# Expert input rows gathered through an inverse permutation made by TensorE, in place of a scatter of all node rows

## The diff under test

`routed_x`, its zero fill and the 50 scatters go. The normalized rows are stored in node order (`rows_x`) by five DMAs while the gate is still at work. From `place_x` VectorE makes for each of the 50 columns a one-hot of the slot within its tile, multiplied by the node's number, and a one-hot of the tile; TensorE multiplies the two and sums over the 50 columns in one bank of PSUM, which gives the node number of each of the 58 x 128 slots (zero for an empty slot). GpSimd then gathers the rows of one expert tile at a time into four buffers. The eight bit steps of the edge features run after expert rounds 1 to 8, the column tiles after those, and TensorE's loop over the rounds is unrolled.

```diff
     table0 = nc.dram_tensor("relation_table", (NT * P * NR, D), F32, kind="Internal").ap()
     table1 = nc.dram_tensor("gat_table", (NT * P, ROW), F32, kind="Internal").ap()
     sorted0 = nc.dram_tensor("sorted_edges", (P * T + P * EC, 2), I32, kind="Internal").ap()
-    routed_x = nc.dram_tensor("routed_nodes", (TE * P, D), F32, kind="Internal").ap()
+    rows_x = nc.dram_tensor("node_rows", (NT * P, D), F32, kind="Internal").ap()
     routed_y = nc.dram_tensor("routed_outputs", (TE * P, D), F32, kind="Internal").ap()
     cols_t = nc.dram_tensor("column_rows", (T, P), BF16, kind="Internal").ap()
 
...
         W12 = sb("W12", [P, NT, 2])
         D12 = sb("D12", [P, 2, NT])
         place_x = sb("place_x", [P, 2, NT], I32)
+        idx_x = idx0[:, 0:TE]
         expert_row = sb("expert_row", [1, TE + 2], I32)
 
         stats = sb("stats", [P, NT, 6])
...
         hot = wk(9280, 2 * NX * NT).rearrange("p (k e t) -> p k e t", k=2, e=NX)
         hot_sum = wk(10080, NX * NT)
         hot_count = wk(10280, NX * NT)
+        inv_i = [wk(10480 + a * 2 * NT, 2 * NT).bitcast(I32).rearrange("p (k t) -> p k t", k=2) for a in range(2)]
+        inv_slot, inv_tile = [wk(10480 + a * 2 * NT, 2 * NT).rearrange("p (k t) -> p k t", k=2) for a in (2, 3)]
+        inv_id = wk(10480 + 8 * NT, NT)
+        inv_toh = wk(5120, 2 * NT * TE).rearrange("p (c t) -> p c t", t=TE)
+        inv_soh = [wk(8192 + a * P, P) for a in range(4)]
         b1_b = wk(0, NX * H0)
-        xt = [wk(6400 + b * D, D) for b in range(2)]
+        xt = [wk(4096 + b * D, D) for b in range(XR)]
         xT = [wk(6912 + b * D, D) for b in range(2)]
         hp = [wk(7424 + b * H0, H0) for b in range(2)]
         hT = [wk(8448 + b * H0, H0) for b in range(2)]
...
                 store_table0(i * 2, 0)
                 store_table0(i * 2 + 1, 1)
             store_table0(NT - 1, 0)
-            with sp.Fori(0, TE // 2) as q:
-                sp.dma_start(routed_x[ds(q * (2 * P), 2 * P), :].rearrange("(p r) d -> p (r d)", r=2),
-                             wk(10816, 2 * D)).then_inc(rx_zero, 16)
             for b in range(2):
                 sp.wait_ge(sc_done[b], 16 * SC * scatters)
             sp.dma_start(sorted_sb[:, :, :], sorted0[0:P * T, :].rearrange("(p t) w -> p t w", t=T)).then_inc(sorted_in, 16)
...
                          col_T[:, 0:whole * P].rearrange("p (c s) -> p c s", s=P)).then_inc(cols_out, 16)
             sp.dma_start(cols_t[whole * P:T, :], col_T[0:T - whole * P, whole * P:(whole + 1) * P]
                          ).then_inc(cols_out, 16)
-            sp.wait_ge(rx_in, 16 * 2 * NT)
+            for g in range(NG):
+                sp.wait_ge(xn_ok, g + 1)
+                sp.dma_start(rows_x[g * GC:(g + 1) * GC, :].rearrange("(t p) d -> p t d", p=P),
+                             XN3[:, g * GT:(g + 1) * GT, :]).then_inc(xn_out, 16)
+            sp.wait_ge(xn_out, 16 * NG)
+            sp.wait_ge(xn_tr, NG)
             sp.dma_start(b1_b, b10.rearrange("e h -> (e h)").unsqueeze(0).to_broadcast([P, NX * H0])).then_inc(bias_in, 16)
-            for b in range(2):
-                sp.dma_start(xt[b], routed_x[b * P:(b + 1) * P, :]).then_inc(xt_in[b], 16)
 
             def store_outputs(i, b):
                 sp.wait_ge(ye_ok, i + 1)
                 sp.dma_start(routed_y[ds(i * P, P), :], ys[b]).then_inc(ys_out[b], 16)
 
-            def load_and_store(j, first):
+            with sp.Fori(0, ER) as j:
                 for b in range(2):
-                    sp.wait_ge(xt_tr, j * 2 + (b + 1))
-                    sp.dma_start(xt[b], routed_x[ds(j * (2 * P) + (b + 2) * P, P), :]).then_inc(xt_in[b], 16)
-                    if not first:
-                        store_outputs(j * 2 + (b - 2), b)
-
-            load_and_store(0, True)
-            with sp.Fori(1, ER - 1) as j:
-                load_and_store(j, False)
-            for i in range(TE - 4, TE):
-                store_outputs(i, i % 2)
+                    store_outputs(j * 2 + b, b)
 
             sp.wait_ge(l2_mm, TE)
             for e in range(NX):
...
             for b in range(2):
                 pool.wait_ge(t_out[b], RB + stores[b])
             pool.wait_ge(order_ok, 1)
-            pool.wait_ge(rx_zero, 16 * (TE // 2))
             for i in range(rounds4):
                 gathers(idx0, table0, G, g_used, 1, i, g_in, 2)
             for b in range(BUF):
                 pool.wait_ge(g_used[b], LEAD + rounds4)
 
 
-            pool.wait_ge(xn_ok, NG)
-            pool.wait_ge(place_ok, 1)
-            for t in range(NT):
-                for k in range(2):
-                    pool.indirect_dma_start(routed_x, bass.IndirectOffsetOnAxis(ap=place_x[:, k, t:t + 1], axis=0),
-                                            XN_all[:, t * D:(t + 1) * D], None).then_inc(rx_in, 16)
+            pool.wait_ge(xn_out, 16 * NG)
+            pool.wait_ge(inv_ok, 1)
+            for i in range(TE):
+                if i >= XR:
+                    pool.wait_ge(xt_tr, i - XR + 1)
+                pool.indirect_dma_start(xt[i % XR], None, rows_x,
+                                        bass.IndirectOffsetOnAxis(ap=idx_x[:, i:i + 1], axis=0)
+                                        ).then_inc(xt_in[i % XR], 16)
 
             for b in range(2):
                 pool.wait_ge(ys_out[b], 16 * ER)
...
                     pe.wait_ge(lg_ok, LEAD + g - 1)
                     gate_logits(0)
             totals_mm(3)
+            for c in range(2 * NT):
+                pe.wait_ge(inv_oh, c + 1)
+                pe.matmul(bank[7][:, 0:TE], inv_soh[c % 4], inv_toh[:, c, :], start=(c == 0),
+                          stop=(c == 2 * NT - 1)).then_inc(inv_mm, 1)
 
 
             e_regs = [pe.alloc_register(f"pe_e{k}") for k in range(3)]
 
-            def turn_nodes(i, b, at):
-                pe.wait_ge(xt_in[b], at)
+            def turn_nodes(i, b):
+                pe.wait_ge(xt_in[i % XR], 16 * (i // XR + 1))
 
                 wait_from(pe, xT_ok, i - 1)
                 for k in range(KD):
-                    tr = pe.transpose(bank[6 + b][:, k * P:(k + 1) * P], xt[b][:, k * P:(k + 1) * P], ident[:, :])
+                    tr = pe.transpose(bank[6 + b][:, k * P:(k + 1) * P], xt[i % XR][:, k * P:(k + 1) * P], ident[:, :])
                 tr.then_inc(xt_tr, 1)
 
             def first_layer(i, b, e):
...
                 for b in range(2):
                     i = j * 2 + b
                     if not last:
-                        turn_nodes(i + 2, b, j * 16 + 32)
+                        turn_nodes(i + 2, b)
                     turn_hidden(i, b)
                     if b == 0 or not last:
                         first_layer(i + 1, 1 - b, es[b + 1])
...
             pe.matmul(bank[5][:, 0:T], ones[0:1, :], bucket_f0, start=True, stop=True).then_inc(brow_step, 1)
             pe.wait_ge(w0_in, 16 * 2 * NX)
             for b in range(2):
-                turn_nodes(b, b, 16)
+                turn_nodes(b, b)
             pe.load(e_regs, expert_row[0:1, 0:3])
             first_layer(0, 0, pe.snap(e_regs[0], min_val=0, max_val=NX - 1))
             expert_round(0, False)
-            with pe.Fori(1, ER - 1) as j:
+            for j in range(1, ER - 1):
                 expert_round(j, False)
             expert_round(ER - 1, True)
 
...
                 step.settle()
                 last = dve.tensor_scalar(place_x[:, k, :], hot_sum[:, k * NT:(k + 1) * NT], -1.0, 0.0,
                                          ALU.add, ALU.max)
-            last.then_inc(place_ok, 1)
+            step.done(last)
+            step.settle()
+
+            dve.wait_ge(xn_out, 16 * NG)
+            step.done(dve.tensor_scalar(inv_i[0], place_x[:, :, :], P - 1, None, ALU.bitwise_and))
+            step.done(dve.tensor_scalar(inv_i[1], place_x[:, :, :], 7, None, ALU.logical_shift_right))
+            step.done(dve.tensor_scalar(inv_id, iota_b[:, :], float(P), node_id[:, 0:1], ALU.mult, ALU.add))
+            step.settle()
+            step.done(dve.tensor_copy(inv_slot, inv_i[0]))
+            step.done(dve.tensor_copy(inv_tile, inv_i[1]))
+            step.settle()
+            step.done(dve.tensor_tensor(inv_toh, iota_tile[:, 0:TE].unsqueeze(1).to_broadcast([P, 2 * NT, TE]),
+                                        inv_tile.rearrange("p k t -> p (k t)").unsqueeze(2)
+                                        .to_broadcast([P, 2 * NT, TE]), ALU.is_equal))
+            step.settle()
+            for c in range(2 * NT):
+                if c >= 4:
+                    dve.wait_ge(inv_mm, c - 3)
+                dve.tensor_scalar(inv_soh[c % 4], iota_p[:, :], inv_slot[:, c // NT, c % NT:c % NT + 1],
+                                  inv_id[:, c % NT:c % NT + 1], ALU.is_equal, ALU.mult).then_inc(inv_oh, 1)
+            dve.wait_ge(inv_mm, 2 * NT)
+            dve.tensor_copy(idx_x[:, :], bank[7][:, 0:TE]).then_inc(inv_ok, 1)
             bucket_of_tiles(TE, NX, work[0:1, 9280:9280 + TE * (NX - 1)], work[0:1, 9700:9700 + TE],
```

(34 more changed lines are left out.)

## What the kernel has to compute

```python
x = x + _L0_gnn_ref(_layernorm(x), ...)
# _L0_ffn_ref on _layernorm(x):
xn = (x - mu) * jax.lax.rsqrt(var + EPS) * gamma + beta
logits = jnp.einsum('bsd,de->bse', xn, Wr) + br
top_vals, top_idx = jax.lax.top_k(logits, K)            # K = 2
w = jax.nn.softmax(top_vals, axis=-1)
for e in range(E):                                      # E = 8
    h = jax.nn.gelu(jnp.einsum('bsd,dh->bsh', xn, W1[e]) + b1[e], approximate=False)   # 256 -> 512
    y_e = jnp.einsum('bsh,hd->bsd', h, W2[e]) + b2[e]                                  # 512 -> 256
    y = y + y_e * w_full[..., e, None]
...
x = x + _L1_gnn_ref(_layernorm(x), edge_index, ...)
x = x + _L1_ffn_ref(_layernorm(x)[None], ...)[0]
```

## Baseline

| What | us |
|---|---|
| Time, median of three | 2987.82 |
| Profiled execution, its own time | 2984.21 |
| Its span in the trace | 2982.4 |
| Busy: TensorE / VectorE / ScalarE / GpSimd | 2261.9 / 1897.5 / 1049.0 / 1411.3 |
| From one expert tile's output store to the one after next (L502, 1380.21 and 1388.76) | 8.55 |
| VectorE's last instruction ahead of the expert rounds (L1856), its start | 1128.50 |
| One scatter of node rows (L636), GpSimd | 0.96 when nothing disturbs it |
| Four one-hots 128x128 f32 on VectorE (L1669, a row at 987.08) | 1.11 |
| One-hots of 5408 elements a partition on VectorE (L1896) | 5.78 |
| Indirect gather of a tile (L603), from issue to landing | 2.8 |

### Profiler output for the unedited kernel

How to read it: one execution, slowest core, us unless ns; L and a number is a source line. 1 busy time by engine, 2 the same in 40 slices (tenths; PEclk the granted TensorE clock), 3 DMA queues, 4 the chain that set the end, 5 groups by cost and what they waited for, 6 DMA issues and landing times.

```text
span 2982.4 us, 47591 instructions
## 1 busy us (share of the span) xinstructions
PE 2261.9 (76%) x12729; PEld 1525.7 (51%) x12730; DVE 1897.5 (64%) x4278; ACT 1049.0 (35%) x2084; POOL 1411.3 (47%) x1533
## 2 busy tenths in 40 slices
PE   0098977777767341999468886888888889999998
PEld 0043433333333241666356664566666567777776
DVE  3979988888888771444549997777777642212212
ACT  0076644444444210222366662111111133433433
POOL 1377757666766325000668885777777600000000
PEclk9999989999999755999765555988888899999999
DMA  2056014443333302211621111333333400000000
GB/s 64 0 231 225 1 30 155 136 127 92 97 93 93 49 21 107 63 60 62 189 75 46 48 46 43 102 104 103 102 103 102 91 1 9 0 9 9 0 9 8
DMA packets 119191, 216.50 MB, mean 73 GB/s; under 512 B 31051, under 2 KB 79841, under 8 KB 115681
## 3 DMA queue, kind: packets, MB, share of 16 engines
q0 software_dynamic: 51904, 123.31, 15.2%
q1 hardware_dynamic: 67232, 92.62, 9.3%
HBM read 160.58 MB, written 55.26 MB: 72 GB/s over the span
## 4 chain that ended last, share of the span: by engine, by line
PE 31%; POOL 24%; DVE 22%; issue 14%; DVEq 4%; DMA 3%; ACT 1%; SPq 1%; POOLq 0%; ACTq 0%
POOL arena L603 13%; PE banks L924 12%; PE banks L952 6%; DVE work L1561 5%; POOL arena L651 5%; DVE X L1682 4%; PE banks L877 4%; PE banks L862 3%; DVE work L1560 2%; POOL routed_nodes L636 2%; DVE work L1669 2%; POOL arena L661 2%; PE banks L766 1%; DVE work L1513 1%; POOL work L644 1%
## 5 line engine op out<-in xcount | busy, mean ns | idle before, releaser
L603 POOL DMA_INDIRECT work<-relation_table,idx x416 | 397.9, 957 | 190.3 <-issue 137.0
L779 PE MATMUL banks<-work 128*128 128x416 f16 x1624 | 356.8, 357 | 167.3 <-DVE work L1561 155.3
L603 POOL DMA_INDIRECT arena<-gat_table,idx x416 | 413.5, 994 | 146.0 <-issue 126.0
L1073 PE MATMUL banks<-arena 128*128 128x260 f32 x832 | 307.3, 496 | 85.7 <-DVE work L2086 84.0
L779 PEld LDWEIGHTS banks<-work 128*128 128x128 f16 x1624 | 125.9, 100 | 391.0 <-DVE work L1561 258.0
L1956 DVE SCALAR_TENSOR_TENSOR X<-banks,wf,X 128x256 f32 (+1 forms) x200 | 88.9, 480 | 350.0 <-PE banks L952 350.0
L1209 ACT ACTIVATE work<-iota_tile,early 128x416 f16<-128x416 f16 x280 | 177.4, 634 | 379.1 <-PE banks L779 369.0
L615 POOL DMA_INDIRECT sorted_edges<-early x224 | 225.8, 1008 | 178.1 <-DVE early L1537 107.6
L1561 DVE SCALAR_TENSOR_TENSOR work<-banks,early 128x256 f16<-128x256 f32 (+1 forms) x560 | 309.5, 592 | 0.7 <-PE banks L779 0.6
L1295 ACT ACTIVATE arena<-banks,bn_t,bn_s 128x320 f32<-128x320 f32 x320 | 196.3, 616 | 311.9 <-PE banks L924 311.7
L1073 PEld LDWEIGHTS banks<-arena 128*128 128x128 f32 x832 | 164.3, 230 | 198.1 <-DVE work L2086 131.1
(11 more groups left out here) (307 smaller groups left out, 3834.7 us busy)
## 6 DMA issues: line engine op xcount, KB each, us to landing
relation_table<-work SPq DMA_DIRECT2D x25, 1024.0 KB, 3.9
work<-column_rows SPq DMA_DIRECT2D x104, 128.0 KB, 2.9
arena<-in_L_ffn_W_dram SPq DMA_DIRECT2D x16, 512.0 KB, 4.7
routed_nodes<-work SPq DMA_DIRECT2D x29, 256.0 KB
work<-routed_nodes SPq DMA_DIRECT2D x58, 128.0 KB, 2.0
routed_outputs<-work SPq DMA_DIRECT2D x58, 128.0 KB, 1.7
work<-relation_table,idx POOLq DMA_INDIRECT x416, 2.8
arena<-gat_table,idx POOLq DMA_INDIRECT x416, 2.8
```

What stands on the lines that cost most here:

```text
L603: pool.indirect_dma_start(dest[c][u], None, table, bass.IndirectOffsetOnAxis(ap=idx[:, at:at + 1], axis=0)).then_inc(arrived[c], 16)
L779: mm = pe.matmul(bank[at + f][:, 0:T], slot_oh[u][:, f * P:(f + 1) * P], tile_oh[u], start=(first and u == 0), stop=(last and u == 3))
L1073: pe.matmul(bank[u][:, 0:AGG], S2[b][:, u, :], G2[b][:, u, :], start=True, stop=True).then_inc(acc2_mm[b], 1)
```

## Timing with the edit

New time over old: 0.9941, so faster.

The changed kernel takes 2968.57 us (median of four, 2966.86 to 2969.18) against 2987.59 us (2985.67 to 2989.76): the ratio is 0.9941, with an interval of 0.9929 to 0.9953, so 19.0 us faster.

A forecast was written before the change was run, and what follows sets the result against it. A serial chain of slots, 50 scatters and read-back was taken to bound the kernel where the change acts, TensorE the expert rounds after it. 2987.8 - 52 + 14 - 3 = 2947 us, range 2933 to 2964.

The forecast's parts named there:

- the large term: Chain from slots to first expert bias addition: taking scatters, their landing and read-back off it starts the rounds 52 us earlier.
- Start of the rounds 52 us earlier: Ahead of the expert rounds: first bias addition at about 1130 us in place of 1181.96, with the 50 scatters gone.
- The mis-sized term: Inverse permutation after the slots: 50 one-hot and matmul pairs at about 0.35 us, 17.5 us; 22 us in all with copy.
- The bit steps of the edge features return 12 us, 1.5 us a round: First expert rounds: eight 2.3 us VectorE steps moved in delay the hidden-layer copy, which had 0.8 us to spare.
- The column tiles (three more VectorE instructions) return 2 us: Expert rounds: column tiles, moved there from ahead of them, give back 2 us of the gain.
- Unrolling TensorE's loop saves 3 us: Expert rounds: the unrolled TensorE loop may save 3 us.
- the way to a slower kernel that the forecast feared most: Late unrolled code costs each of 58 tiles 1 us; permutation matmul pairs wait 1.2 us each: slightly above 3040 us; slower 0.03.

## Looking back

### Why the prediction was wrong

The forecast was 2947 us, in a range of 2933 to 2964; the kernel took 2968.57. The direction was right, and the large term nearly. The main cause of the measured gain is that 50 indirect scatters, their landing and the read-back are off the chain: from the slots to the first bias addition of the experts 88.5 us became 41.1, a gain of 47.4. Of this 26.0 us belong to the inverse permutation and the gather, and 21.4 to VectorE's work for the edge features, which had to leave this stretch, as the run with that work put back in its old place shows (62.5 us). The gain of 47.4 shrank to 19 in all: 18.9 us were returned in the expert rounds, where that work had been put, and 9.4 in the attention sums, for which the forecast had no term.

- **Start of the rounds 52 us earlier: the mechanism held, measured 47.4.** The mis-sized term is the inverse permutation: 26.2 us to the indices, where the forecast had 22. It read "20 records in 4.08 us" as 20 matmuls of 0.20 us, took this to double at a low clock, and went on with 0.35 us a pair. Those records belong to 10 fp32 matmuls, two records each, and the granted clock around them was 0.50 already, so a matmul took 0.41 us as it stood. The 50 new matmuls made 100 records in 21.59 us, 0.43 us each, at a granted clock of 0.50; the forecast had 17.5 us. That it missed by 4 us only is luck: half a matmul was taken for one, and the low clock, which was in the 0.20 us already, was added again. TensorE is the bound of that loop, not VectorE's one-hots.

- **The bit steps of the edge features return 12 us, 1.5 us a round: right in kind, measured 1.2 us a round, 9.7 in all.** TensorE takes its instructions in order, and each copy that it needs queued behind a bit step on VectorE; TensorE then stood 1.25 us. With the bit steps and column tiles moved into the rounds of the old kernel, and nothing else, its rounds rose from 8.55 to 9.7 us as well and the kernel took 3002.5 us, 15.1 more. With them put back ahead of the rounds in the new kernel, the rounds took 8.55 us and the kernel 2970.6. So moving this work off the chain gained 21.4 us there and gave 17.2 back in the rounds; in the kernel's time the 2 us that it was worth don't stand out of the noise.

- **The column tiles (three more VectorE instructions) return 2 us: wrong, about 7.** The forecast priced their own length and not what they stand beside. The eighth bit step, the column tiles and 1.3 us of entering the loop made one block, in which TensorE stood for 5.6 us and then ran at 1.2 GHz: eight matmuls took 3.78 us and not 1.9. With the column tiles alone taken out of that place, the ninth and tenth rounds took 9.80 and 8.56 us in place of 15.98 and 9.36; 3.0 of the 6.3 us saved in the rounds were lost again ahead of them.

- **Unrolling TensorE's loop saves 3 us: wrong, nothing.** Undisturbed rounds take 8.55 us looped or unrolled. Nor did it cost anything, and the way to a slower kernel that the forecast feared most, code that comes too late and a full round trip for each matmul of the permutation, didn't show: those matmuls ran at 0.43 us each. (The sum of that case is 3050 us, not 3040.)

- **No term for the start of the rounds: 2.4 us.** From the first bias addition to the first output 5.7 us became 8.0. TensorE had stood 5.9 us ahead of its first transposes of the hidden layer, where it had stood 1.3 in the old kernel, and ran the first tile at a granted clock of 0.50 in place of 1.00 (four first-layer matmuls in 3.6 us, later 1.9). The rounds in all: 9.7 + 7.0 + 2.4, less 0.3 in the first round, makes up the 18.9 us measured (but for rounding), where the forecast had 11.

- **Nothing behind the rounds: the step that failed most.** The forecast had no term for the stages that the change doesn't touch, and gave no reason. The attention sums took 546.0 us and not 536.6 in the profiled runs, the largest single part of the 25.7 us by which the gain between the profiled runs (15.3) fell short of the 41 forecast. GpSimd paces that stage by issuing 416 indirect gathers. An issue takes 0.95 us, and up to 1.4 if it begins while VectorE is making one-hots from two inputs in SBUF; if the one-hots begin second, it stays at 0.95. That made 62 issues long in the old kernel and 87 in the new. The difference is mostly the twelfth of the sixteen issues of a round, beside which the one-hots began 0.1 us ahead in place of just behind: it holds 8.5 of the 10.1 us by which GpSimd was busier.

  With the one-hots reading one input from PSUM, and made one instruction earlier, 3 issues were long, the stage took 516.8 us in the new kernel and 517.2 in the old, and the two kernels lay 27.5 to 29 us apart, not 19.0. So 8 to 10 us of the change's gain were lost there; without that loss it lies inside the range forecast. It is not the inverse gather that does it: the old kernel with only its bit steps and column tiles moved had 548.1 us there. Which detail of the work ahead sets this shift of 0.1 us was not found, and that cause stays open; the six profiles in which the one-hots read SBUF alone have the stage at 536.6 to 548.1 us. The Trainium skill, GPSIMD Engine Reference, § 1 Specifications, says that GpSimd's interfaces to SBUF are shared with VectorE, in contention with instructions in a 2-port mode or with two SBUF inputs; the drop from 90 long issues to 3 agrees, for two SBUF inputs.

A like delay was in the rows of the kernel before: beside the bit steps a scatter issue took 1.8 to 2.5 us, and with these steps moved away 0.96 in the same stretch, so that the scatters ended 9.1 us sooner. The forecast put the scatters at a flat 1.27 us, which made no difference to it, since it took the end of the old chain from the trace.

In sum, by the profiles: 47.4 gained; 18.9 returned in the rounds, 9.4 in the attention sums; 0.5 gained between them; 2.3 and 2.0 lost in the unchanged stages ahead and at the end, which vary by as much among the eight profiles (the sums of the relational layer take 571.1 to 574.8 us). That leaves 15.3 between the profiled runs, and 19.0 between the medians.

### What to carry to other kernels

Work that is moved off the chain into a loop is not free because the engine has idle time there: what counts is how late the copy may be that the bound engine waits for, here about 0.8 us. Pieces of 2.3 us cost 1.2 us a round, and one of them stacked with the column tiles and the loop's entry cost 7 us more; shorter pieces are the next thing to try, and no run here did. Count how many records an instruction leaves before dividing a group's time by its count. Where GpSimd's issuing of indirect DMAs paces a stage, look at what VectorE has running when an issue begins: a row that VectorE read again and again from SBUF was better in PSUM, which together with the change of order was worth 19.7 us in the old kernel and 31 in the new, where the order alone was worth 7. And expect a stage paced in this way to move by some us under any change ahead of it.

### What the runs showed that was not expected

- An indirect DMA issue on GpSimd went from 0.95 us to as much as 1.4 when it began during a 0.69 us one-hot instruction of VectorE with both inputs in SBUF. It stayed at 0.95 when the one-hots began after it, and beside the same instruction with one input in PSUM, which took 0.68, in either order.
- Beside a bit step of VectorE (one input, in SBUF, int32 to bf16) a gather issue in the rounds took 2.6 us in place of 0.94.
- Letting two neighbouring VectorE instructions of the attention sums change places, with no work added or removed, changed the attention stage from 546.0 to 541.3 us and the kernel from 2968.57 to 2961.57.
